# The quantised FFN behind a long LSTM: integers kept as bytes inside f16 cells, one transposition for each maximum, and a reordered product stage

**Profile.** The page is one execution under the profiler, slowest core; times in us unless marked ns, Lnnn a source line. Parts: engine busy times, 40 slices in busy tenths (PEclk is TensorE's granted clock), DMA queues, the critical chain, the costliest instruction groups (busy, mean ns, idle before and its releaser), DMA issues.

```text
span 314.7 us, 9064 instructions
## 1 busy us (share of the span) xinstructions
PE 259.0 (82%) x3383; PEld 153.3 (49%) x3383; DVE 217.9 (69%) x1057; ACT 182.8 (58%) x579; POOL 68.2 (22%) x100
## 2 busy tenths in 40 slices
PE   7429969999988899999999899988888888858343
PEld 2227735556665566656565565555444454422010
DVE  6887886886667777675877785556565655466983
ACT  5358994757878777487545666544244242247660
POOL 5702135920020078400200101020000000005600
PEclk9956998999999999699999999999999999995957
DMA  3414301000001000000000000000000000000003
GB/s 77 125 43 117 75 8 35 3 2 2 3 3 35 2 3 3 2 2 1 2 2 3 3 2 2 3 2 1 2 1 2 2 0 3 0 2 0 0 0 134
DMA packets 7500, 5.59 MB, mean 18 GB/s; under 512 B 1697, under 2 KB 6305, under 8 KB 7457
## 3 DMA queue, kind: packets, MB, share of 16 engines
q1 hardware_dynamic: 7168, 4.89, 5.9%
q10 hardware_dynamic: 288, 0.13, 0.2%
HBM read 2.40 MB, written 1.05 MB: 11 GB/s over the span
## 4 chain that ended last, share of the span: by engine, by line
PE 42%; DVE 29%; ACT 17%; issue 6%; DMA 3%; POOL 1%; SPq 1%; DVEq 0%; ACTq 0%
PE bank L1403 15%; PE bank L1422 7%; ACT tanh_c L1049 6%; DVE prod L1877 5%; DVE gates_sb L1880 5%; DVE h_hi L1885 5%; ACT gates_sb L1044 5%; DVE neg_max L1680 4%; DMA xT_sb<-xT 3%; PE bank L1250 2%; PE bank L1309 2%; PE bank L1194 2%; DVE h_lo L1889 2%; PE bank L1112 2%; DVE mods L1969 1%
## 5 line engine op out<-in xcount | busy, mean ns | idle before, releaser
L1422 PE MATMUL bank<-ident_b,zero_w 128*128 128x512 bf16 x278 | 81.4, 385 | 0.0
L1044 ACT ACTIVATE gates_sb<-bank 128x64 f32<-128x64 f32 x128 | 28.7, 224 | 59.1 <-PE bank L1403 55.8
L1877 DVE SCALAR_TENSOR_TENSOR prod<-gates_sb 128x32 f32<-128x32 f32 x128 | 24.7, 193 | 41.6 <-ACT gates_sb L1044 38.7
L1403 PEld LDWEIGHTS bank<-h_hi,wh_hi 128*128 128x128 f16 x508 | 22.1, 97 | 63.2 <-DVE h_hi L1885 60.1
L1049 ACT ACTIVATE tanh_c<-gates_sb 128x16 f32<-128x16 f32 x128 | 27.6, 216 | 38.8 <-DVE gates_sb L1880 36.1
L1403 PE MATMUL bank<-h_hi,wh_hi 128*128 128x16 f16 x508 | 32.7, 172 | 17.7 <-DVE h_hi L1885 16.8
L1885 DVE TENSOR_TENSOR h_hi<-o_scaled,tanh_c 128x16 f16<-128x16 f32 x128 | 22.7, 177 | 25.1 <-ACT tanh_c L1049 24.8
L1403 PE MATMUL bank<-h_lo,wh_hi 128*128 128x16 f16 x508 | 32.6, 172 | 0.4
L1422 PEld LDWEIGHTS bank<-ident_b,zero_w 128*128 128x128 bf16 x278 | 23.7, 98 | 18.2 <-issue 7.7
L820 ACT ACTIVATE probs<-bank,gain_max 128x512 f32<-128x512 f32 (+1 forms) x44 | 29.4, 676 | 2.9 <-PE bank L1203 2.5
L1403 PE MATMUL bank<-h_hi,wh_lo 128*128 128x16 f16 x508 | 31.0, 169 | 0.0
(11 more groups left out here) (235 smaller groups left out, 461.9 us busy)
## 6 DMA issues: line engine op xcount, KB each, us to landing
xT_sb<-xT SPq DMA_DIRECT2D x4, 256.0 KB, 4.4
v_all<-v_tok SPq DMA_DIRECT2D x16, 64.0 KB, 2.0
outT<-probs SPq DMA_DIRECT2D x3, 256.0 KB, 2.5
v<-v_tok SPq DMA_DIRECT2D x16, 32.0 KB, 1.9
wh_sb<-Wh SPq DMA_DIRECT2D x1, 256.0 KB, 2.7
wx_sb<-Wx SPq DMA_DIRECT2D x1, 256.0 KB, 3.9
outT<-probs SPq DMA_DIRECT2D x2, 128.0 KB, 2.8
ffn_nat<-w_down SPq DMA_DIRECT2D x1, 176.0 KB, 2.5
```

The costliest lines, as they stand in the source:

```text
L1044: A.activation(gates_sb[:, now, 0:GATES * B], bank[(t // BANK_STEPS) % 2][:, slot:slot + GATES * B], ACT.Tanh, scale=scale).then_inc(gates ...
L1403: ins = E.matmul(bank[dst][:, col:col + B], w[:, g * P:(g + 1) * P], h[:, part, :], start=False, stop=True, skip_group_check=True)
L1422: E.matmul(bank[1 - ((t + 1) // BANK_STEPS) % 2][:, :], zero_w[:, :], ident_b[:, :].unsqueeze(1).broadcast_to([P, 4, P]), start=False, sto ...
L1877: V.scalar_tensor_tensor(out=prod[:, :], in0=G[:, now, 0:2 * B], scalar=1.0, in1=G[:, now, 3 * B:5 * B], op0=ALU.add, op1=ALU.mult).then_i ...
```

**Starting point.**

| | us |
|---|---|
| median of 3 runs | 316.65 (316.32 to 317.17) |
| the profiled execution | 316.45 |
| its span, first to last instruction | 314.7 |
| last LSTM state written | 279.95 |
| first FFN product starts | 283.61 |
| last product of gate and up starts | 294.8 |
| last sum with the residual ends | 310.69 |

**Task.**

```
def _act_fake_quant(x, clip_factor):
    scale = jax.nn.sigmoid(clip_factor) * jnp.max(jnp.abs(x)) / QMAX
    return jnp.clip(_ste_round(x / scale), -QMAX - 1.0, QMAX) * scale
xq = _act_fake_quant(x, clip_x[0])
gate = jnp.einsum('bsh,ih->bsi', xq, _weight_fake_quant(w_gate))     # 128 -> 352
up = jnp.einsum('bsh,ih->bsi', xq, _weight_fake_quant(w_up))
h = _act_fake_quant(jax.nn.silu(gate) * up, clip_down[0])
return jnp.einsum('bsi,hi->bsh', h, _weight_fake_quant(w_down))      # 352 -> 128
```

**Patch.**

1. Integers as bytes of f16 cells. The operands of PE become f16. An f16 whose upper byte is 0x64 has the value 1024 plus its lower byte. In steps 116 to 123 of the LSTM, ACT fills all cells of `xq` and `hq` with that upper byte (8 copies of 512 f32 columns from a constant). Rounding then writes one unsigned byte, the integer plus 128, into the lower byte of each cell, and the casts go. The constant 1152 in each cell is taken off in PSUM: before each product, PE multiplies the same weights by a column of -1152 that is read 512 times (`less_zero`), and the product accumulates on it.
2. Maxima. The last LSTM step writes no `h_hi` and `h_lo`; step 126 makes the maximum of all but the last step, so that behind step 127 one short reduction is left. PE transposes the column read 128 times, so that every partition gets the whole row, DVE reduces 128 x 128, and the product with ones goes. The sigmoids of the clip factors are made in step 117.
3. Gate and up in the order `FFN`: 6 pairs by way of POOL with 3 buffers, 6 straight from PSUM on DVE. Gate and up have a semaphore count each, so that silu starts when the gate is there.
4. Rounding of h: ACT rounds one chunk of quad 0 and quads 1 and 2, DVE two chunks of quad 0 and quad 3. Down and stores go in the order 0, 1, 3, 2.
5. Zero matmuls: the 4 of step 126 go; 4 come behind the first transposition, 5 behind the gate and up products, 7 behind the second transposition, 3 behind the first down product.

```
+        FFN = ((0, 1, False), (0, 0, False), (0, 2, True), (1, 1, False), (1, 2, True), (1, 0, True),
+               (2, 1, False), (2, 2, True), (2, 0, True), (3, 1, False), (3, 2, True), (3, 0, False))
+        FFN_BANK = (4, 6, 2)
+        H_ON_ACT = ((0, slice(1, 2)), (1, ALL_K), (2, ALL_K))
+        H_ON_DVE = ((0, slice(0, 1)), (0, slice(2, 3)), (3, ALL_K))
+        H_COUNTS = {0: (1, 2), 1: (2, 0), 3: (0, 3), 2: (3, 0)}
+        DOWN_ORDER = (0, 1, 3, 2)
+        ZEROS_SPREAD = ((0, 4), (5, 7))
+        ZEROS_DOWN = (3, 0, 0, 0)
...
+                if t in UPPERS_AT:
+                    n = UPPERS_AT.index(t)
...
+                    A.activation(out, two_upper[:, :].broadcast_to([P, 512]), ACT.Copy).then_inc(uppers, 1)
...
+                silu = silu_p if on_pool else silu_direct
+                if m >= len(silu):
+                    ac.wait_ge(h_pool if on_pool else h_done, m - len(silu) + 1)
+                A.activation(silu[m % len(silu)][0:rows, :], bank[b0][0:rows, :], ACT.Silu, scale=gu_scale[0:rows, 0, k:k + 1]).then_inc(silu_done, 1)
+                if on_pool:
+                    ac.wait_ge(gateup, 2 * n + 2)
+                    A.activation(up_p[m % PRODUCT_BUFFERS][0:rows, :], bank[b0 + 1][0:rows, :], ACT.Copy,
+                                 scale=gu_scale[0:rows, 1, k:k + 1]).then_inc(up_done, 1)
...
+            def spread_max(n):
+                pe.wait_ge(amax_part, n + 1)
+                E.transpose(bank[0][:, 0:P], amax[:, 4 * n:4 * n + 1].broadcast_to([P, P]), ident_f[:, :]).then_inc(amax_all, 1)
+            def less_zero(b0, m, k, rows_in, rows_out, start):
+                w = fqT[0:rows_in, 2, k, :] if m == 2 else fqT[:, m, k, 0:rows_out]
+                E.matmul(bank[b0][0:rows_out, :], w, minus_zero[0:rows_in, :].broadcast_to([rows_in, 512]), start=start, stop=False)
...
+            for k in (1, 0, 2):
+                for m in range(2):
+                    less_zero(FFN_BANK[k] + m, m, k, P, chunk_rows(k), True)
             spread_max(0)
+            zeros_tail(1, ZEROS_SPREAD[0][1])
+            for n, (c, k, on_pool) in enumerate(FFN):
...
+                for m in range(2):
                     if c >= 1:
+                        if m == 0:
+                            pe.wait_ge(silu_done, last + 1)
                         else:
+                            pe.wait_ge(up_done if FFN[last][2] else h_done, same_kind(last) + 1)
+                        less_zero(b0 + m, m, k, P, rows, True)
+                    E.matmul(bank[b0 + m][0:rows, :], fqT[:, m, k, 0:rows], xq[:, c * QUAD:(c + 1) * QUAD],
+                             start=False, stop=True).then_inc(gateup, 1)
+            zeros_tail(1, ZEROS_SPREAD[1][0])
+            pe.wait_ge(silu_done, len(FFN))
+            pe.wait_ge(up_done, sum(f[2] for f in FFN))
+            for c in (0, 1, 2):
+                for k in range(IC):
+                    less_zero(2 + c, 2, k, chunk_rows(k), P, k == 0)
+            pe.wait_ge(h_done, sum(not f[2] for f in FFN))
+            for k in range(IC):
+                less_zero(5, 2, k, chunk_rows(k), P, k == 0)
             spread_max(1)
+            zeros_tail(1, ZEROS_SPREAD[1][1])
...
+            def round_x(c):
                 tok = slice(c * QUAD, (c + 1) * QUAD)
+                V.tensor_scalar(xq_8[:, tok], hidden[:, tok], xscale[:, 1:2], BYTE_ZERO, ALU.mult, ALU.add).then_inc(xq_ready, 1)
...
+            direct(0)
+            largest(0)
+            direct(1)
+            largest(1)
+            largest(2)
+            direct(3)
+            largest(3)
+            largest(4)
+            direct(6)
+            largest(6)
+            largest(5)
+            largest(7)
+            direct(9)
+            largest(8)
+            largest(9)
+            direct(11)
+            largest(11)
+            largest(10)
...
             round_h(0)
+            round_h(1)
+            mark(V.tensor_scalar(xscale[:, 2:3], fscale[:, 2, 0:1], xscale[:, 4:5], None, ALU.mult))
             round_h(2)
```

More of the change, by code:

```diff
@@ L15 @@
 I8 = mybir.dt.int8
+U8 = mybir.dt.uint8
 P = 128
@@ L1486, in _, with zeros_tail @@
                 side(t)
+            def zeros_tail(b0, n):
+                for _ in range(n):
+                    E.matmul(bank[b0][:, :], zero_w[:, :], ident_b[:, :].unsqueeze(1).broadcast_to([P, 4, P]), start=True, stop=True)
             def spread_max(n):
                 pe.wait_ge(amax_part, n + 1)
-                E.transpose(bank[0][0:1, 0:P], amax[:, 4 * n:4 * n + 1], ident_f[:, :]).then_inc(amax_row, 1)
-                pe.wait_ge(amax_one, n + 1)
-                E.matmul(bank[1][:, 0:1], ones_row[:, :], amax[0:1, 4 * n + 1:4 * n + 2], start=True,
-                         stop=True).then_inc(amax_all, 1)
@@ new lines, in _ @@
+            pe.wait_ge(fqT_ready, 2)
+            pe.wait_ge(ffn_pads, 3)
+            for k in (1, 0, 2):
+                for m in range(2):
+                    less_zero(FFN_BANK[k] + m, m, k, P, chunk_rows(k), True)
+            spread_max(0)
+            zeros_tail(1, ZEROS_SPREAD[0][1])
+            for n, (c, k, on_pool) in enumerate(FFN):
+                if c != FFN[max(n - 1, 0)][0] or n == 0:
+                    if c in X_ON_ACT:
+                        pe.wait_ge(xq_ready_a, X_ON_ACT.index(c) + 1)
+                    else:
+                        pe.wait_ge(xq_ready, c + 1 - sum(a < c for a in X_ON_ACT))
+                b0, rows = FFN_BANK[k], chunk_rows(k)
+                if c >= 1:
+                    last = [m for m in range(n) if FFN[m][1] == k][-1]
+                for m in range(2):
@@ L1501, in _ @@
                     if c >= 1:
-                        pe.wait_ge(silu_done, n - IC + 1)
-                        if i < POOLED:
-                            pe.wait_ge(up_done, (c - 1) * POOLED + i + 1)
-                        else:
-                            pe.wait_ge(h_done, c)
-                    for m in range(2):
-                        ins = E.matmul(bank[2 + 2 * i + m][0:rows, :], fqT[:, m, k, 0:rows],
-                                       xq[:, c * QUAD:(c + 1) * QUAD], start=True, stop=True)
@@ L1863, in side @@
                     V.reciprocal(finv[:, :, :], fscale[:, :, :]).then_inc(finv_ready, 1)
+                if t == SIG_AT:
+                    v.wait_ge(exp_clip, 1)
+                    then(V.tensor_scalar(sig[:, :], sig[:, :], 1.0, None, ALU.add))
+                    then(V.reciprocal(sig[:, :], sig[:, :]))
                 if FCLIP_AT <= t < FCLIP_AT + 3:
```

246 lines of the change are left out of this document (107 added, 139 removed), and 2 rows, old and new, of the table FILLER.

**Effect.** Change in run time: -2.6%.

The kernel after takes 308.15 us (median of 4 runs, 307.59 to 308.39), the kernel before in the same group of runs 316.91 (316.32 to 317.27): a ratio of 0.9735, with a 95% interval of 0.9703 to 0.9767. The forecast was 308.8. The profiled execution is one of 308.25 us with a span of 306.1. Medians and their ranges are of all runs, ratios and their intervals only of those within 1.5% of the fastest of their kernel, so a ratio need not be the quotient of two medians.

The account below looks back on a forecast made before the run. Bound: the chain of waits behind the LSTM, 31.00 us from 279.69 to 310.69. Gains 1.68 + 1.38 + 0.56 + 4.38 = 8.00, less 0.15, 7.85: 316.45 to 308.60, plus 0.20 for the median, 308.8; range 307.0 to 311.5.

Parts of the forecast that it names:

- A: Last LSTM state to first gate product, through the first maximum and rounding: gain 1.68 us.
- B: First gate product to second transposition, the gate and up stage: 14.12 us instead of 15.50, gain 1.38.
- C: Second maximum, from second transposition to its reciprocal's end: 1.18 us instead of 1.74, gain 0.56.
- D: Second reciprocal's end to last sum's end, rounding of h and down products: 5.46 us instead of 9.84, gain 4.38.
- DVE is the bound: Gate and up stage: DVE's products and maxima take 11.84 us, against 10.3 for ACT and 8.8 for PE.
- three signs of being wrong: PEclk at 0.50 between 282 and 302, byte writes over 0.7 us, or a PE queue, not DVE, ending stage B.
- first rival: Roundings: byte writes go one element at a time, costing 1.1 us together, time 309.9; chance 0.10.
- second rival: LSTM steps 116 to 123: ACT's fills stretch each by 0.2 us, 1.6 in all, time 310.4; chance 0.04.
- third rival: Down products: the clock falls behind the second maximum only, last sum at reciprocal's end + 9.6, time 312.9; chance 0.06.
- the fourth: Gate and up onward: clock falls near 282, stays at 0.50, time 323.5; chance 0.04, half with clock back, near 314.
- The end: Stores behind the last sum: the last half queues behind the quad before, a loss of 0.15 us.

Follow-up runs that it names:

- experiment 5: Kernel after with the old spreading of both maxima (row of 128, DVE on one partition, product with ones) put back: 310.01 us, ratio 0.9773.
- experiment 3: Kernel before with zero matmuls put into PE's idle places behind the LSTM, nothing else: 315.48 us, ratio 0.9944.
- experiment 6: Kernel after with the old division of pairs, 8 by POOL and 4 straight from PSUM, and DVE's order to suit: 308.31 us in one run.
- experiment 4: Kernel after with int8 tiles and DVE's casts put back, a column of zeros in place of -1152: 312.79 us, ratio 0.9815.
- experiment 8: Kernel after with ACT's fills in three LSTM steps instead of eight (copies of 1024, 1536 and 1536 columns): 310.92 us in one run.
- experiment 1: Kernel after without the 19 zero matmuls behind the LSTM, products by the column of -1152 kept: 310.36 us, ratio 0.9758.
- experiment 2: Kernel after without zero matmuls behind the LSTM, first six products by the column moved to where each bank is first used: 313.13 us, ratio 0.9814.

**Why the prediction was right.**

Steps A to D came within 0.12 of the forecast each, and the mechanism of each is in the trace. Not all reasons were right, and that the time came within 0.65 was in part luck. The LSTM's end came only 0.17 later than in the kernel before, though it lies anywhere within 5.1 us over the profiles, and the same kernel took 310.82 in another group of runs, in which the kernel before took 317.89. Between the two spans 8.60 was gained for the 7.85 forecast; most of that difference is the end, which I had wrong.

- **A**: 1.80 instead of 1.68. From the last state's write to the transposition it is 0.44, where I had 0.43. The wider transposition costs 0.06 as taken (0.36 to the reduction's start, 0.30 in experiment 5), and the reduction of 128 columns takes 0.29 on 128 partitions, as on one. But from the transposition to the reciprocal's end it is 1.11, not 1.18. With the product with ones put back it is 1.47 in experiment 5, where it was 1.56 before; 0.08 of this lies between the transposition's start and the reduction's (0.38 before). In the kernel before, two operations on the sigmoids stand in DVE's queue at that place; experiment 3, which has them there too, takes 0.38 to the first reduction and 0.30 to its second, where there are none, both at a clock of 1.00. So the most likely cause is that the sigmoids are now made in step 117, which I had priced at nothing; no run moves them alone. C has the same 0.07.
- **B**: 14.12, as forecast; DVE's longest wait for POOL is 0.49, for the 0.54 forecast. But "DVE is the bound" is half of it: experiment 6 takes two products from DVE and gives ACT two operations more, and the stage gets 0.73 longer. PE's twelve products behind ACT's last operation end the stage just as well. Of my three signs of being wrong, that a PE queue ends stage B, the last has come as a tie.
- **C and D**: 0.63 and 4.36. C took 1.74 before, and 1.47 in experiment 3 with the clock at 1.00: about 0.27 of the 0.63 goes with the clock, and the other 0.36 is what experiment 5 gives for the product with ones. The forecast of 0.56 had 0.38 for the product and no reason for the other 0.18. Experiment 4 gives 3.90 of D to the casts.
- **Byte writes**: 488 ns, so the first rival falls. The Trainium skill, "VectorE: DVE Perf Modes", section "Mode 2×_2P", which asks nothing of the step, agrees with this; the 1.71 ns per column that the Trainium skill, "Vector Engine (DVE) Microarchitecture Reference", section 5.2, gives for an output that hops 4 KiB at every element would be, as an estimate from that page, 0.88 us for 512 columns, and is not seen for a step of two bytes.
- **Fills**: free to within 0.07, by the rows here; in experiment 8 a copy of 1.04 is free too. The second rival falls.
- **The clock**: 1.00 all through, as forecast, but the zeros were not needed for it: the six products ahead of the transposition were enough (experiment 1), and in experiment 3 zeros alone held it from 282 to 290. The third rival didn't come; the fourth had its place right and its price wrong, 3.1 at most for 15, because the clock is back near 290 in experiment 2. I had read the 8 us at 0.50 of the earlier trace rows, 7.40 of them busy, as a clock that doesn't come back. The same trace of the kernel before shows it back from about 292 on:

```profile
292.00:294.00 2.00, 1.56 (x6) 0.42 (x4) 1.48 (x3) 2.00 (x4) 1.97 (x2) 0.91 0.00 0
294.00:298.00 4.00, 0.59 (x2) 0.13 (x2) 3.97 (x7) 2.55 (x5) 3.01 (x3) 1.00 0.00 0
```

- **The end**: I had -0.15 for the stores, it was +0.60. Behind the last sum 4.01 us passed before and 3.41 after; the other kernels here have 3.3 to 3.6. So what I had wrong is the time of the kernel before, not the stores of the kernel after. In the kernel before a transfer of instructions lies among the stores, near 312.2, and in the kernel after none from 301 to the span's end. But experiment 3 has such a transfer in the same place and takes 3.58, which speaks against it as the cause. What held the end of the kernel before stays open.

The parts by themselves, each put back or taken out alone, are 5.06 for the casts, 0.76 for the product with ones, 0.66 for the division of pairs, 0 for the third buffer and 3.13 for the clock with the products moved. They add to 9.61, more than the stretch's 8.77, though two parts are in none of them: the shorter way from the last state to the first transposition (0.44 for 0.93) was not taken back by any run, nor was the reduction in step 126 that it rests on. The clock is worth less with the old program around it, 2.09 at most in experiment 3; that DVE's casts, on which PE waited there, hid a part of a slow PE is my reading of it, and no run shows it by itself.

**What to carry to other kernels.**

A conversion between rounding and matmul that can be folded into the number's own cell takes a whole pass off the engine that ends the stage; look for it first where one engine both converts and does the last sums. Before filling PE's pauses with zero matmuls, see whether useful work can stand there: here six products that were needed anyway were enough to hold the clock, in one experiment without any zeros. Where three engines stand level, move work only together with the order of the others, and compare by the stretch that was changed when the rest of the program varies by more than the gain.

**What the runs showed of the hardware.**

- A write of one byte into every second byte, from f32, takes 488 ns for 512 columns and 1279 for 1536 on DVE, against 479 for int8 without gaps.
- A PE pause of 1.36 behind 1.47 of matmuls and a transposition, and one of 1.84 behind the second transposition, left the clock at 1.00 (experiment 1); pauses of 1.50 and 1.36 with one transposition of 0.29 between them did not (experiment 2). In the kernel before PE stood still for 3.91 ahead of the second transposition, and the clock still read 1.00 from 296 to 298 and 0.80 from 298 to 300. What length of pause it takes does not come out of these.
- The same LSTM, step for step, can lose about 0.9 us near 79 us, 1.4 us near 120 us and 1.1 us near 170 us to a granted clock that falls in one execution and not in another; ahead of the fall near 124 us PE was busy for 2.00 of 2 us.
